# Attention order: one longer TensorE piece behind each three score pairs, output transposes at pair 8, projections spread over four head groups, first maximum sent first

### What does this kernel compute?

```python
x = x + 0.5 * _L0_ffn_ref(_layernorm(x), ...)      # experts
x = x + _L0_attn_ref(_layernorm(x), ...)           # attention, 256 keys from a strided convolution, no mask
x = x + 0.5 * _L0_ffn_ref(_layernorm(x), ...)
x = x + 0.5 * _L1_ffn_ref(...)                     # causal attention on a layer norm, then experts
x = x + _L1_attn_ref(_layernorm(x), ...)           # causal attention
x = x + 0.5 * _L1_ffn_ref(...)                     # causal attention, then experts
...
att = jnp.einsum('bhqd,bhkd->bhqk', q, k) / np.sqrt(D)
att = jnp.where(causal, att, -jnp.inf)             # causal stages only
att = jax.nn.softmax(att, axis=-1)
out = jnp.einsum('bhqk,bhkd->bhqd', att, v)
out = out.transpose(0, 2, 1, 3).reshape(B, T, C)
return out @ out_w.T + out_b
```

### What was edited?

The table `when` moves the other TensorE work to pairs 2, 5, 8 and 11 of a causal unit (2, 4, 5, 6 and 7 of a convolved one); output transposes go to pair 8 (6). The projections of a sequence and its output are spread over the four groups. In GpSimd's program the normalisation for sequence b+2 moves from group 2 to group 0. The first sequence's key split moves from GpSimd to VectorE. Queries and keys get their own semaphores, and the DRAM scratch gets two buffers. SyncE sends the first maximum after the loads of groups 0 and 1, ahead of those of groups 2 and 3, and writes a sequence's key parts one group later than its query parts. Left out below: the names of the semaphores, their totals, the new buffer `restk`, and ScalarE's waits, which name the new semaphores.

```diff
--- before.py
+++ after.py
@@ -52,6 +52,7 @@
 MROW = ROWS
 KMAX = ROWS
 KSC = MROW + 3
+WRITES = NPROD
 
 
 SC_BANK = 0
@@ -156,14 +157,14 @@
                   + [(kb, heads, S - kb * P) for kb in (2, 3) for heads in ((0, 2), (1, 3))])
         maxes = ([(3, (h,), 512) for h in (1, 0, 3, 2)] + [(2, (h,), 384) for h in (1, 0, 3, 2)]
                  + [(qb, heads, (qb + 1) * P) for qb in (1, 0) for heads in ((1, 3), (0, 2))])
-        when = {"x_T": 0, "value_p": 1, "max_T": 1, "nm": 2, "q": 3, "o_out": 3, "o_T": 5, "value0": 6, "k": 7,
-                "ctx_T": 7, "v": 7, "value1": 9, "out": 9}
+        when = {"value_p": 2, "max_T": 2, "o_out": 2, "nm": 2, "x_T": 5, "k": 5, "ctx_T": 5, "value0": 5, "o_T": 8,
+                "q": 11, "v": 11, "out": 11, "value1": 11}
         early, late = ((0,), (1,)), (2, 3)
     else:
         chunks = [(kb, (h,), 512) for kb in range(KB) for h in (0, 1, 2, 3)]
         maxes = [(qb, heads, nk) for qb in range(TB) for heads in ((1, 3), (0, 2))]
-        when = {"x_T": 0, "value_p": 1, "max_T": 1, "nm": 2, "q": 2, "o_out": 3, "o_T": 4, "value0": 5, "k": 5,
-                "ctx_T": 5, "v": 5, "out": 7}
+        when = {"value_p": 2, "max_T": 2, "o_out": 2, "nm": 2, "x_T": 4, "k": 4, "ctx_T": 4, "value0": 5, "o_T": 6,
+                "q": 7, "v": 7, "out": 7}
         early, late = ((0,),), (1,)
     NCH, NMX = len(chunks), len(maxes)
     at = [sum(len(c[1]) * c[2] for c in chunks[:i]) for i in range(NCH)]
@@ -181,14 +182,16 @@
 
         b, g = u // G, u % G
         events = [("value_p", u - 1), ("o_out", u - 1), ("o_T", u - 1)] if u else []
-        if u and g == 0:
-            events += [("ctx_T", b - 1), ("out", b - 1)]
         if u + 1 < U:
             events += [("max_T", u + 1), ("nm", u + 1)]
+        if g == 0 and b + 1 < B:
+            events += [("v", b + 1)]
+        if g == 1 and b:
+            events += [("ctx_T", b - 1), ("out", b - 1)]
+        if g == 2 and b + 2 < B:
+            events += [("x_T", b + 2), ("q", b + 2)]
         if g == 3 and b + 2 < B:
-            events += [("x_T", b + 2), ("q", b + 2), ("k", b + 2)]
-        if g == 1 and b + 1 < B:
-            events += [("v", b + 1)]
+            events += [("k", b + 2)]
         events += [(f"value{i}", u) for i in range(len(early))]
         plan = []
         for i in range(NCH):
...
@@ -494,13 +497,26 @@
                     nc.vector.tensor_tensor(dst[:, n * S:(n + 1) * S], PS[:, MISC, :], residual[:, n * S:(n + 1) * S],
                                             ALU.add).then_inc(s.res_done.h, 1)
 
+            def split_first_keys():
+
+                full, n = k.k32[:, 0:nk], nk
+                dve.wait_ge(*s.k_free.at(1))
+                hi, mid, lo = (k.parts[:, 1, j, 0:n] for j in range(3))
+                nc.vector.tensor_copy(hi, full).then_inc(s.sk_step.h, 1)
+                dve.wait_ge(*s.sk_step.at(1))
+                nc.vector.tensor_tensor(k.restk[:, 0:n], full, hi, ALU.subtract).then_inc(s.sk_step.h, 1)
+                dve.wait_ge(*s.sk_step.at(2))
+                nc.vector.tensor_copy(mid, k.restk[:, 0:n]).then_inc(s.sk_step.h, 1)
+                dve.wait_ge(*s.sk_step.at(3))
+                nc.vector.tensor_tensor(lo, k.restk[:, 0:n], mid, ALU.subtract).then_inc(s.kp_ready.h, 1)
+
             statistics(nc, k, dve, src, twice)
-            for b in range(2):
-                norm(b)
-                if conv and b == 0:
-                    convolve(b)
-                if b == 0:
-                    value_rows(b)
+            norm(0)
+            if conv:
+                convolve(0)
+            norm(1)
+            split_first_keys()
+            value_rows(0)
             if conv:
                 convolve(1)
             for u in range(2):
@@ -526,17 +542,19 @@
 
                 full, n = (k.q32, S) if side == 0 else (k.k32[:, 0:nk], nk)
                 pool.wait_ge(*(s.q_free if side == 0 else s.k_free).at(b + 1))
-                if side == 0 and b >= 1:
-                    pool.wait_ge(*s.parts_written.at(16 * 2 * NPROD * b))
+                if b >= 1:
+                    pool.wait_ge(*(s.q_written if side == 0 else s.k_written).at(16 * WRITES * b))
+                n_before = 2 * b + side - (b >= 1)
                 hi, mid, lo = (k.parts[:, side, j, 0:n] for j in range(3))
                 pool.tensor_copy(hi, full).then_inc(s.sp_hi.h, 1)
-                pool.wait_ge(*s.sp_hi.at(2 * b + side + 1))
+                pool.wait_ge(*s.sp_hi.at(n_before + 1))
                 pool.tensor_tensor(k.rest[:, 0:n], full, hi, ALU.subtract).then_inc(s.sp_rest.h, 1)
-                pool.wait_ge(*s.sp_rest.at(2 * b + side + 1))
+                pool.wait_ge(*s.sp_rest.at(n_before + 1))
                 pool.tensor_copy(mid, k.rest[:, 0:n]).then_inc(s.sp_mid.h, 1)
-                pool.wait_ge(*s.sp_mid.at(2 * b + side + 1))
-                pool.tensor_tensor(lo, k.rest[:, 0:n], mid, ALU.subtract).then_inc(s.pq_ready.h, 1)
-                pool.wait_ge(*s.pq_ready.at(2 * b + side + 1))
+                pool.wait_ge(*s.sp_mid.at(n_before + 1))
+                done = s.qp_ready if side == 0 else s.kp_ready
+                pool.tensor_tensor(lo, k.rest[:, 0:n], mid, ALU.subtract).then_inc(done.h, 1)
+                pool.wait_ge(*done.at(b + 1))
 
             def spread(b, g):
                 if g == 0:
@@ -581,14 +599,11 @@
                 pool.tensor_tensor(base, base, broadcast_rows(w.ob, TB), ALU.add).then_inc(s.ob_added.h, 1)
 
             split(0, 0)
-            split(1, 0)
             for g in range(G):
                 spread(0, g)
             split(0, 1)
+            max_split(0)
             split(1, 1)
-            add_bias(0)
-            max_split(0)
-            add_bias(1)
             for u in range(U):
                 b, g = u // G, u % G
                 if u + 1 < U:
@@ -597,33 +612,39 @@
                     spread(b, 3)
                 if g >= 1 and b + 1 < B:
                     spread(b + 1, g - 1)
-                if g == 2 and b + 2 < B:
-                    norm(b + 2)
-                    add_bias(b + 2)
-                if g == 3 and b + 2 < B:
-                    split(0, b + 2)
-                    split(1, b + 2)
+                if b + 2 < B:
+                    if g == 0:
+                        norm(b + 2)
+                    if g == 1:
+                        add_bias(b + 2)
+                    if g == 3:
+                        split(0, b + 2)
+                        split(1, b + 2)
+                if u == 0:
+                    add_bias(0)
+                    add_bias(1)
 
 
         @block.sync
         def _(sp):
-            def write_parts(b):
-                if b >= 1:
+            def write_parts(b, side):
+                parts, n, scratch = ((Q_PARTS, S, k.q_dram), (K_PARTS, nk, k.k_dram))[side]
+                ready, written = ((s.qp_ready, s.q_written), (s.kp_ready, s.k_written))[side]
+                if b >= 2:
                     for g in range(G):
-                        sp.wait_ge(*s.qk_landed[g].at(64 * b))
-                for side, parts, n, scratch in ((0, Q_PARTS, S, k.q_dram), (1, K_PARTS, nk, k.k_dram)):
-                    sp.wait_ge(*s.pq_ready.at(2 * b + side + 1))
-                    for r, part in enumerate(parts):
-                        sp.dma_start(scratch[r, :, :, 0:n].rearrange("d h t -> h d t"),
-                                     k.parts[:, side, part, 0:n]).then_inc(s.parts_written.h, 16)
+                        sp.wait_ge(*s.qk_landed[g].at(64 * (b - 1)))
+                sp.wait_ge(*ready.at(b + 1))
+                for r, part in enumerate(parts):
+                    sp.dma_start(scratch[b % 2, r, :, :, 0:n].rearrange("d h t -> h d t"),
+                                 k.parts[:, side, part, 0:n]).then_inc(written.h, 16)
 
             def load(b, g):
-                sp.wait_ge(*s.parts_written.at(16 * 2 * NPROD * (b + 1)))
                 if b >= 2:
                     sp.wait_ge(*s.sc_full.at((4 * (b - 2) + g + 1) * NCH))
-                for arr, scratch, n in ((k.qa, k.q_dram, S), (k.ka, k.k_dram, nk)):
+                for arr, scratch, written, n in ((k.qa, k.q_dram, s.q_written, S), (k.ka, k.k_dram, s.k_written, nk)):
+                    sp.wait_ge(*written.at(16 * WRITES * (b + 1)))
                     for half in range(2):
-                        heads = scratch[:, :, g * HG:(g + 1) * HG, 0:n].rearrange("r d (s f) t -> (r d) f s t", f=2)
+                        heads = scratch[b % 2, :, :, g * HG:(g + 1) * HG, 0:n].rearrange("r d (s f) t -> (r d) f s t", f=2)
                         sp.dma_start(arr[half * HALF:half * HALF + ROWS, b % 2, g, :, 0:n],
                                      heads[:, half, :, :]).then_inc(s.qk_landed[g].h, 16)
 
@@ -635,20 +656,25 @@
                     sp.dma_start(k.qa[row:row + HALF + 1:HALF, b % 2, g, :, :].rearrange("f s (q t) -> f (s q) t", t=P),
```

(33 more changed lines are left out.)

### What did one profiled run look like?

The page is one execution under the profiler, slowest core; times in us unless marked ns, Lnnn a source line. Parts: engine busy times, 40 slices in busy tenths (PEclk is TensorE's granted clock), DMA queues, the critical chain, the costliest instruction groups (busy, mean ns, idle before and its releaser), DMA issues. The chain is left out here.

```text
span 2417.3 us, 45319 instructions
## 1 busy us (share of the span) xinstructions
PE 1716.5 (71%) x16814; PEld 968.4 (40%) x16816; DVE 1386.5 (57%) x3045; ACT 1024.3 (42%) x2086; POOL 908.7 (38%) x1420
## 2 busy tenths in 40 slices
PE   3426777765459898963886389999689989944872
PEld 2322233234335455542342155555345545532431
DVE  5554666645457666757211677677366666576213
ACT  1212556531126666640221166666446666620220
POOL 1223434301334544300776334443145354103773
PEclk9965999865759999975888599999779999956996
DMA  6132222101432232100343422321033213011434
GB/s 202 50 107 79 66 56 71 51 29 43 139 86 75 58 91 68 55 28 27 89 93 81 112 81 68 87 76 55 8 100 85 78 55 94 16 52 26 94 89 130
DMA packets 223570, 178.28 MB, mean 74 GB/s; under 512 B 32967, under 2 KB 211279, under 8 KB 222976
## 3 DMA queue, kind: packets, MB, share of 16 engines
q1 hardware_dynamic: 213120, 157.50, 22.9%
q0 software_dynamic: 10240, 17.96, 3.7%
HBM read 104.47 MB, written 72.35 MB: 73 GB/s over the span
## 5 line engine op out<-in xcount | busy, mean ns | idle before, releaser
L475 DVE TENSOR_REDUCE mx<-PS 128x2 f32<-128x512 f32 (+3 forms) x1408 | 802.9, 613 | 372.9 <-PE PS L216 284.7
L376 ACT ACTIVATE pt<-PS 128x512 f32<-128x512 f32 (+2 forms) x1408 | 715.5, 533 | 445.5 <-PE PS L216 323.6
L328 PE MATMUL PS<-qa,ka 51*128 51x512 bf16 (+3 forms) x1792 | 502.8, 322 | 41.7 <-ACT pt L376 18.0
L231 PE MATMUL PS<-ka,qa 48*128 48x256 bf16 (+3 forms) x2048 | 516.5, 311 | 11.7 <-DMA ka<-k_parts 9.4
L216 PE MATMUL PS<-mask_q,identh 64*128 64x128 bf16 (+1 forms) x3072 | 359.6, 209 | 0.0
L285 PE MATMUL PS<-pt,vs 128*32 128x512 f32 (+3 forms) x3584 | 356.4, 490 | 2.1 <-ACT pt L376 1.9
L216 PE MATMUL PS<-mask_k,identh 64*128 64x64 bf16 (+1 forms) x3072 | 346.0, 203 | 0.0
L986 POOL DMA_INDIRECT pt<-xn_rows,idx x160 | 165.6, 1035 | 429.0 <-DVE idx L916 381.4
L328 PEld LDWEIGHTS PS<-qa,ka 51*128 51x128 bf16 x1792 | 165.8, 94 | 329.4 <-ACT pt L376 197.1
L216 PEld LDWEIGHTS PS<-mask_q,identh 64*128 64x128 bf16 x3072 | 278.6, 98 | 39.0 <-issue 11.3
L216 PEld LDWEIGHTS PS<-mask_k,identh 64*128 64x128 bf16 x3072 | 270.9, 96 | 45.0 <-issue 4.5
(11 more groups left out here) (197 smaller groups left out, 2277.4 us busy)
## 6 DMA issues: line engine op xcount, KB each, us to landing
pt<-in_f_w SPq DMA_DIRECT2D x96, 256.0 KB, 2.9
q_parts<-parts SPq DMA_DIRECT2D x192, 128.0 KB, 2.4
qa<-q_parts SPq DMA_DIRECT2D x256, 96.0 KB, 2.3
k_parts<-parts SPq DMA_DIRECT2D x144, 128.0 KB, 2.4
ka<-k_parts SPq DMA_DIRECT2D x192, 96.0 KB, 2.4
pt<-y_rows SPq DMA_DIRECT2D x64, 256.0 KB, 5.3
xn_rows<-xn SPq DMA_DIRECT2D x32, 256.0 KB, 2.3
qa<-nm SPq DMA_DIRECT2D x384, 4.0 KB
```

The source lines that it names most:

```text
L231: mm = pe.matmul(PS[:, bank, i * n:(i + 1) * n], k.qa[rows, b % 2, g, h // 2, qb * P:(qb + 1) * P], k.ka[rows, b % 2, g, h // 2, 0:n], sta ...
L328: mm = pe.matmul(PS[:, bank, i * n:(i + 1) * n], k.ka[rows, b % 2, g, h // 2, kb * P:(kb + 1) * P], k.qa[rows, b % 2, g, h // 2, q0:S], st ...
L376: nc.scalar.activation(k.pt[:, u % 2, at[c]:at[c] + len(heads) * n], PS[:, SC_BANK + c % RING, 0:len(heads) * n], ACT.Exp, scale=SCORE_SCA ...
L475: nc.vector.tensor_reduce(out, PS[:, MX_BANK + t % RING, 0:len(heads) * n] .rearrange("p (h n) -> p h n", n=n), AX.X, ALU.max).then_inc(s. ...
```

### What were the times without the change?

| | before |
|---|---|
| median of three runs | 2423.39 us |
| profiled execution, its own time | 2418.98 us |
| its span | 2417.3 us |
| TensorE matmul busy | 1716.5 us (71%) |
| VectorE busy | 1386.5 us (57%) |
| ScalarE busy | 1024.3 us (42%) |
| GpSimd busy | 908.7 us (38%) |
| exponentials, ScalarE (L376) | 715.5 us in 1408 |
| maximum reductions, VectorE (L475) | 802.9 us in 1408 |
| values, TensorE (L285) | 356.4 us in 3584 |
| output transposes, TensorE (L297) | 84.9 us in 512, 88.5 us idle before them |

### Faster or slower?

Run time went down by 4.8%.

The changed kernel takes 2307.64 us (median of 8 runs, 2301.0 to 2313.54) against 2422.96 us before: a ratio of 0.9521, 95% interval 0.9502 to 0.9541. It is 115 us faster.

What follows compares the result with a forecast made beforehand. The prediction took TensorE to set the pace, with only its idle time winnable. Crediting 38 us in the causal stages and 15 us in the convolved one gave 2423 - 53 = 2370 us, range 2335 to 2402.

Steps and rivals of the forecast that it cites:

- Only TensorE's idle time can be won.: Steady attention groups: arithmetic is untouched, so only TensorE's idle time can be won, some 10% causal and 24% convolved.
- The scores' waits in the weight-load queue are mostly overlapped, and part of what is freed comes back there.: Causal window: scores wait 43.3 us in 250 for exponentials, mostly overlapped; even spacing shortens this, other waits' gains partly return.
- The two waits that stand in the rows are 75 us in three causal stages, and half is kept.: Causal stages: output transposes' wait for copies 40 us, entry transposes' wait for GpSimd's normalisation 35 us; half credited, 38 us.
- The convolved stage gives 15 us.: Convolved stage, about 230 us with TensorE 24% idle: should give some 15 us.
- the separate semaphores and the second scratch buffer as harmless: Separate signals and double-buffered scratch: only loosen waits off the path; no time credited.
- The starts give zero.: Each stage's start: later loads queue behind the first maximum, so zero is counted, with a risk of 2 us per stage.
- The 3 us promised: Each stage's start: sending the first maximum's pieces first promises about 3 us, before counting the loads queued behind it.

### Why was the prediction right in its direction and wrong in its size?

The main cause of the 115 us, the largest single part, is the spacing of TensorE's value pieces, one behind each three score pairs. Moving these alone, with the maximum's transpose one pair later beside the first of them, made the kernel 81 us faster (2340.3 us against 2421.7), with the output transposes still waiting 84.1 us for their copy. ScalarE's exponentials free a ring of three banks, and where the long pieces stood at pairs 1, 6 and 9, TensorE first starved ScalarE and then waited for it: the weight loads of the scores waited 197.1 us for exponentials before, 114.7 us with the values spaced, 98.8 us in the whole change. Some of the 81 us is a higher granted clock and not rhythm: of the 89.6 us between the profiled executions an estimated 18 us in the convolved stage (0.90 became 0.98; the rest of its 30.0 us is 31 units at the rate of those that ran at 1.00) and 10.7 us in the causal ones (0.98, 0.99 and 0.98 became 1.00). The rest of the gain is the earlier normalisation (22 us alone) and the later transposes together with the spread projections.

A causal unit without projections, at a granted clock of 1.00 in every kernel, shows the two moves of TensorE's work without that disturbance (us):

| order | unit | TensorE busy | wait for copied values | weight loads' wait for exponentials |
|---|---|---|---|---|
| before | 8.97 | 8.32 | 0.53 | 1.73 |
| output transposes alone later | 8.76 | 8.58 | 0 | 2.10 |
| value pieces alone spaced | 8.61 | 7.95 | 0.66 | 0.84 |
| the whole change | 8.30 | 8.00 | 0 | 0.84 |

The 0.30 us of idle time left in the last row are the value matmuls' own wait for exponentials.

A causal stage that normalises once, all at 1.00 and over 31 units, took 312.4 us in TensorE's old order (in the kernel with the early normalisation alone), 299.8 us with the values spaced and 290.7 us in the whole change.

- **"Only TensorE's idle time can be won."** This step failed, and with it the ceiling of 10% of a causal stage that the forecast took from 225.34 busy us of 250. In the causal stage that normalises once, TensorE's busy time fell from 291.0 to 277.8 us for the same matmuls, 13.2 of the 23.0 us won, and only 1.4 us of these go with the clock (0.99 and 1.00). Busy time counts overlapping matmuls once: the 1792 score matmuls of the whole kernel have the same mean length in both kernels (322 and 321 ns) but cover 502.8 us in one and 481.6 us in the other, because more of them overlap. The Trainium skill says in "Perfetto Trace Analysis", section Identifying the Most-Contended Engine, that matmul busy share is no good measure of the distance to the limit, because the instructions are pipelined. This trace agrees: 93% busy still held 23 us to win, and a further 8.6 us when the maximum rows were sent in time.
- **The scores' waits in the weight-load queue are mostly overlapped, and part of what is freed comes back there.** This is the term that was mis-sized, and its sign was wrong. In the causal stage just named they fell from 59.8 to 21.5 us. The forecast put nothing down for them; the spaced values alone were worth 50 us in the three causal stages (some 40 at the same clock) and 30 us in the convolved one (some 12 at the same clock, an estimate from units that ran at 1.00), where only the first value piece and the maximum's transpose moved, by one pair.
- **The two waits that stand in the rows are 75 us in three causal stages, and half is kept.** The 75 us were too many: the wait for the normalised rows exists only in the two stages that normalise twice, 10.3 us in each, 20.6 us where the forecast counted 35. It was kept whole: starting GpSimd's normalisation two groups earlier, alone, took 10.3 us of idle time from each (and 4.7 us of busy time, with the clock at 1.00 and not 0.98). The wait for the copied values was kept in part where nothing else stood in the way: in a unit without projections the later transposes gave 0.21 us of 0.53, and 0.31 of 0.66 once the values were spaced. In the old order the kernel as a whole was 0.7% slower with them, since the displaced output shared a unit with the value projection and, in the convolved stage, the scores waited 38.4 us for the maximum rows instead. In the changed kernel, putting the transposes back costs 72 us: 0.31 us in each causal unit without projections, and more where transposes, context and projections meet at one pair on one PSUM bank. The effect of this part is not a number of its own; it depends on the others.
- **The convolved stage gives 15 us.** It gave 12.8, the right size by luck. The spaced values alone gave 30.0 us there, at a clock of 0.98 where the whole change had 0.88, and the whole change lost part of that again: the scores waited 43.1 us for the maximum rows there, and some 8 us in each causal stage. Key writes ahead of the rows in SyncE's queue are one cause. Sending the rows first brought the kernel to 2259.7 us, 7.6 to 8.6 us less in each causal stage; in the convolved one the wait fell by 7.3 us, and 35.8 us of it stayed. Nor is the new place of the key writes all of it, for with the old queue order and only the values and output transposes moved this wait was 46.4 us. The forecast counted the separate semaphores and the second scratch buffer as harmless and never asked what shorter units and the new place of the key writes do to the queue.
- **The starts give zero.** Nearly right. In the last causal stage the first exponential came 34.7 us behind the first entry copy, not 37.6, and the first values came only 0.45 us earlier; over the four stages the starts gave 5.2 us. The 3 us promised were given back there, as argued, to what now queues behind the first maximum.

What stays open: how the remaining gain divides between later transposes and spread projections, since neither was tried in the changed kernel with a free bank; how much of the spacing's gain belongs to the maximum's transpose, which always moved with the values; and why the granted clock of the convolved stage differed so much between kernels, 0.98 with the values spaced and 0.84 with the early normalisation alone, which made that stage 12.5 us longer.

### What carries over to other kernels?

Where one engine feeds another through a ring of n buffers, place everything else it does in pieces of even length, one behind each n steps; in a causal stage at the full clock this was worth 12.6 us of 312.4, although no wait at the moved pieces showed it. The rule comes from one kernel and a ring of three. When a wait is removed or a unit shortened, look next at the queues whose work per unit did not shrink: what the next unit needs first goes ahead of what is needed a whole sequence later. And a part of a reordering that is harmful alone may be worth keeping in company, so undo a part from the finished kernel as well as adding it to the old one. Before a stage's gain is put down to an order, compare the granted clock of the two stretches.

### What did the runs show of the hardware?

A matmul group's busy time is not its cost. The same 1792 score matmuls covered 502.8 us in the kernel before, 481.6 us in the changed one and 505.1 us with the transposes alone moved, at a mean of 321 to 322 ns each; the less they overlap, the busier TensorE looks. The waits of the weight-load queue for exponentials (197.1, 98.8 and 243.3 us) moved with the time of these three kernels, while the matmul queue's own list showed 18.0 us of them before. They are no full account either: with the transposes put back into the changed kernel they were 63.3 us, the lowest of all, and the kernel took 2380 us.

The granted clock is not the same for the same work. In the convolved stage TensorE was granted 0.90 on average before, 0.88 in the changed kernel, 0.98 with the values spaced and 0.84 with the early normalisation alone, and the first and the last two ran the same 1506 matmuls, busy for 216.9, 198.3 and 232.9 us. The kernel before ran the same two units (18.76 us, matmuls busy for 13.37) ahead of the same third one in two sequences, and the third took 8.56 us at 1.00 in one and 10.93 us at a mean of 0.69 in the other: what TensorE had just done does not tell them apart.

SyncE needed 3.7 to 4.2 us to issue six part writes, 0.6 to 0.7 us each, and everything behind them in its queue waited that long.
